# Ten one-hot fields in the first step, and a last turn shared by three issuing engines

## The edit

The first step computes all five units, so no tile has a gathered quad of one-hot fields, and 4 of the 260 gathers go. The new unit (0, 4) is placed before (1, 2), and tables 8 and 9 are split earlier for it. In the last tile, GpSimd issues two of the eight transfers to DRAM (`turn_pool`) and two of the seven back (`z_pool`); SyncE and ScalarE issue three each out, and three and two back.

```diff
-FIRST_UNITS = 4
-FIRST_NQ = NQ + 1
-FIRST_ORDER = ((0, 0), (1, 0), (0, 1), (0, 2), (1, 1), (0, 3), (1, 2), (1, 3), (1, 4))
-FIRST_PLACES = (3, 4, 5, 0, 1, 2, 3, 4, 5)
+FIRST_ORDER = ((0, 0), (1, 0), (0, 1), (0, 2), (1, 1), (0, 3), (0, 4), (1, 2), (1, 3), (1, 4))
+FIRST_PLACES = (2, 3, 4, 5, 0, 1, 2, 3, 4, 5)
...
-    if tile < 2:
-        quads.append((NV + UNIT * FIRST_UNITS, UNIT * (UNITS - FIRST_UNITS)))
-    elif tile == TILES - 1:
+    if tile == TILES - 1:
...
         @block.gpsimd
...
+            for h in range(2):
+                pool.wait_ge(gram_kept[h], GBANKS // 2 * TILES)
+            pool.wait_ge(z_in[1], Z_DMAS * 16 * (STEPS - 1))
+            for s in range(1, S4, 2):
+                src, to = strip_out(1, s)[1]
+                pool.dma_start(to, src).then_inc(turn_pool, 16)
+            pool.wait_ge(turn_out[1], TURN_DMAS * 16 * STEPS - 32)
+            pool.wait_ge(turn_pool, 32)
+            for src, to in z_back(TILES - 1)[DQ + 1:]:
+                pool.dma_start(to, src).then_inc(z_pool, 16)
...
         @block.scalar
...
             chunk(7)
             make(0, 3)
             keep_unit(1, 1)
+            keep_quad(1, 0)
+            chunk(8)
+            make(0, 4)
+            keep_unit(0, 3)
+            keep_quad(1, 1)
+            chunk(9)
             make(1, 2)
-            keep_unit(0, 3)
-            keep_quad(0, 4)
-            chunk(8)
-            keep_quad(1, 0)
+            keep_unit(0, 4)
+            keep_quad(1, 2)
             make(1, 3)
             keep_unit(1, 2)
             keep_gram(0)
-            chunk(9)
-            keep_quad(1, 1)
+            keep_quad(1, 3)
             make(1, 4)
             keep_unit(1, 3)
-            keep_quad(1, 2)
+            keep_gram(1)
             make(2, 0)
             keep_unit(1, 4)
-            keep_quad(1, 3)
-            keep_quad(1, 4)
-            keep_gram(1)
...
         @block.vector
...
             makes_of(5, 3, DVE_FILLS)
-            makes_of(6, 0, DVE_FILLS)
-            makes_of(7, 0, 2)
+            chunk(8)
+            makes_of(6, 0, 3)
+            chunk(9)
+            makes_of(6, 3, DVE_FILLS)
+            makes_of(7, 0, DVE_FILLS)
+            makes_of(8, 0, 2)
             keep_bank(0, 0)
-            makes_of(7, 2, 4)
+            makes_of(8, 2, 4)
             keep_bank(0, 2)
-            chunk(8)
-            makes_of(7, 4, DVE_FILLS)
-            makes_of(8, 0, 2)
-            chunk(9)
-            makes_of(8, 2, DVE_FILLS)
-            makes(2, 0, 3)
+            makes_of(8, 4, DVE_FILLS)
+            makes_of(9, 0, 4)
             keep_bank(1, 0)
-            makes(2, 3, 5)
+            makes_of(9, 4, DVE_FILLS)
             keep_bank(1, 2)
-            makes(2, 5, BUFS)
+            makes(2, 0, BUFS)
...
         @block.tensor
...
             unit(1, 1)
+            quad(1, 0)
             unit(0, 3)
-            quad(0, 4)
-            quad(1, 0)
+            quad(1, 1)
+            unit(0, 4)
+            quad(1, 2)
             unit(1, 2)
             products(0)
-            quad(1, 1)
+            quad(1, 3)
             unit(1, 3)
-            quad(1, 2)
+            products(1)
             unit(1, 4)
-            quad(1, 3)
-            quad(1, 4)
-            products(1)
```

More of the change, by code:

```diff
@@ L46 @@
 PIECES = ((0, OH_P // 16 * 16), (OH_P // 16 * 16, OH_P))
-FIRST_UNITS = 4
-FIRST_NQ = NQ + 1
 RING = 8
-assert UNIT * (UNITS - FIRST_UNITS) <= QF
-FIRST_ORDER = ((0, 0), (1, 0), (0, 1), (0, 2), (1, 1), (0, 3), (1, 2), (1, 3), (1, 4))
-FIRST_PLACES = (3, 4, 5, 0, 1, 2, 3, 4, 5)
+FIRST_ORDER = ((0, 0), (1, 0), (0, 1), (0, 2), (1, 1), (0, 3), (0, 4), (1, 2), (1, 3), (1, 4))
+FIRST_PLACES = (2, 3, 4, 5, 0, 1, 2, 3, 4, 5)
 AHEAD = 4
@@ L173, in tower_kernel @@
         h2_made = sem("h2_made")
+        turn_pool = sem("turn_pool")
+        z_pool = sem("z_pool")
         w3_done = sem("w3_done")
@@ L286, in gather @@
                         out=rows[m % RING][:, i, :], out_offset=None,
-                        in_=gathered[GATHERED.index(f)] if f in GATHERED else oh_tables[OH_FIELDS.index(f)],
+                        in_=gathered[GATHERED.index(f)],
                         in_offset=bass.IndirectOffsetOnAxis(ap=idx[:, m, i:i + 1], axis=0),
@@ L331, in spread @@
                 for s in range(S4 // 2 if tile == TILES - 1 else S4):
-                    for src, to in strip_out(u, s):
+                    for src, to in strip_out(u, s)[:1 if tile == TILES - 1 and s % 2 else 2]:
                         sp.dma_start(to, src).then_inc(turn_out[u], 16)
@@ L339, in fetch_z @@
                     sp.wait_ge(w1_done, 2 * (t - 1))
-                sp.wait_ge(turn_out[u], TURN_DMAS * 16 * (tile // 2 + 1))
-                for src, to in z_back(tile)[:DQ] if tile == TILES - 1 else z_back(tile):
+                if tile < TILES - 1:
+                    sp.wait_ge(turn_out[u], TURN_DMAS * 16 * (tile // 2 + 1))
+                else:
+                    sp.wait_ge(turn_out[u], TURN_DMAS * 16 * STEPS - 32)
+                    sp.wait_ge(turn_pool, 32)
+                for src, to in z_back(tile)[:DQ - 1] if tile == TILES - 1 else z_back(tile):
                     sp.dma_start(to, src).then_inc(z_in[u], 16)
@@ L353, in store_tail @@
                 sp.dma_start(out.rearrange("b o -> o b")[:, a:a + TILE], y_sb[HALF_P * u:HALF_P * u + 1, :]).then_inc(y_out, 16)
-            sp.dma_start(idx[:, 0:FIRST_NQ, :], ids_g[:, 0:FIRST_NQ, :]).then_inc(idx_in[0], 16)
+            sp.dma_start(idx[:, 0:NQ, :], ids_g[:, 0:NQ, :]).then_inc(idx_in[0], 16)
             for n in range(AHEAD):
@@ L360, in _ @@
             load_chunk(4)
-            sp.dma_start(idx[:, FIRST_NQ:, :], ids_g[:, FIRST_NQ:, :]).then_inc(idx_in[1], 16)
+            sp.dma_start(idx[:, NQ:, :], ids_g[:, NQ:, :]).then_inc(idx_in[1], 16)
             load_x(0)
@@ L370, in _ @@
             load_chunk(9)
+            load_ids(*FIRST_ORDER[9])
             for dst, src in ((b1_sb, b1), (b2_sb, b2), (w3_sb, w3)):
@@ L586, in _ @@
             for s in range(S4 // 2, S4):
-                for src, to in strip_out(1, s):
+                for src, to in strip_out(1, s)[:1 if s % 2 else 2]:
                     act.dma_start(to, src).then_inc(turn_out[1], 16)
             tail_layer1(0)
-            act.wait_ge(turn_out[1], TURN_DMAS * 16 * STEPS)
-            for src, to in z_back(TILES - 1)[DQ:]:
+            act.wait_ge(turn_out[1], TURN_DMAS * 16 * STEPS - 32)
+            act.wait_ge(turn_pool, 32)
+            for src, to in z_back(TILES - 1)[DQ - 1:DQ + 1]:
                 act.dma_start(to, src).then_inc(z_in[1], 16)
@@ L811, in tail_z @@
             def tail_z(u):
-                pe.wait_ge(z_in[u], Z_DMAS * 16 * STEPS)
+                if u:
+                    pe.wait_ge(z_in[1], Z_DMAS * 16 * STEPS - 32)
+                    pe.wait_ge(z_pool, 32)
+                else:
+                    pe.wait_ge(z_in[0], Z_DMAS * 16 * STEPS)
                 for n in range(N1):
```

## The computation

```python
# B = 2048 items, 26 tables with rows of D = 128 floats
e = jnp.stack([tbl_f[ids[:, f]] for f in range(26)], axis=1)        # (B, 26, 128)
combined = jnp.concatenate([e, x[:, None, :]], axis=1)              # (B, 27, 128)
interact = jnp.einsum('bfd,bgd->bfg', combined, combined)           # (B, 27, 27)
z = interact[:, triu_i, triu_j]                                     # 351 pairs
h = jnp.concatenate([z, x], axis=1)                                 # (B, 479)
h = jnp.maximum(h @ W_top1 + b_top1, 0.0)                           # 512
h = jnp.maximum(h @ W_top2 + b_top2, 0.0)                           # 256
y = h @ W_top3                                                      # (B, 1)
```

## Baseline

| | |
|---|---|
| median of 3 runs | 358.24 us (357.72 to 358.65) |
| the profiled execution | 358.18 us, its span 356.4 us |
| TensorE matmul busy | 331.6 us, 93% of the span |
| VectorE / ScalarE busy | 224.7 us / 152.6 us |
| GpSimd, 260 indirect DMAs (L285) | 249.5 us, first and last start at 4.3 and 331.8 us |
| ScalarE copy of a unit (L435) | mean 798 ns |
| TensorE idle, by its busy time from 36 to 48 us | 0.39 us of 12 |
| TensorE idle, by its busy time from 70 to 95 us | 0.0 us of 25 |
| granted TensorE clock from 320 to 330 us | 0.92 of full |

### Profiler output for the unedited kernel

How to read it: one execution, slowest core, us unless ns; L and a number is a source line. 1 busy time by engine, 2 the same in 40 slices (tenths; PEclk the granted TensorE clock), 3 DMA queues, 4 the chain that set the end, 5 groups by cost and what they waited for, 6 DMA issues and landing times.

```text
span 356.4 us, 9630 instructions
## 1 busy us (share of the span) xinstructions
PE 331.6 (93%) x4052; PEld 311.3 (87%) x4052; DVE 224.7 (63%) x345; ACT 152.6 (43%) x268; POOL 250.3 (70%) x267
## 2 busy tenths in 40 slices
PE   0977998999999999999999999999999998969986
PEld 0977998898999999998999999998999988958875
DVE  5899977961769657792959747793859933200010
ACT  5599876682633223332333323323423233221422
POOL 5777777777777777777777777777777777777200
PEclk9999999999999999999999999999999999969999
DMA  7999326741434335352444424352343224323220
GB/s 184 253 248 223 81 81 195 233 120 53 124 100 129 92 92 133 98 129 54 115 109 123 106 71 137 95 133 68 105 121 111 72 57 134 105 74 106 51 74 1
DMA packets 31457, 40.89 MB, mean 115 GB/s; under 512 B 16911, under 2 KB 23903, under 8 KB 31414
## 3 DMA queue, kind: packets, MB, share of 16 engines
q1 hardware_dynamic: 22259, 22.45, 23.5%
q0 software_dynamic: 8320, 17.06, 18.7%
q10 hardware_dynamic: 835, 0.77, 0.9%
HBM read 32.88 MB, written 7.36 MB: 113 GB/s over the span
## 4 chain that ended last, share of the span: by engine, by line
PE 79%; POOL 8%; DMA 5%; issue 3%; DVE 2%; ACT 1%; ACTq 0%; SPq 0%; DVEq 0%
PE ps_o L730 35%; PE ps_g L775 15%; PE ps_l L799 10%; POOL rows L285 8%; PE ps_t L760 7%; PE ps_l L825 6%; PE ps_l L801 3%; DMA rows<-tbl,idx 3%; PE ps_l L845 1%; DVE onehot L612 1%; DMA idx<-ids_g 1%; DMA turn<-gram 1%; ACT emb L442 1%; PE ps_l L836 1%; DMA z<-turn 1%
## 5 line engine op out<-in xcount | busy, mean ns | idle before, releaser
L285 POOL DMA_INDIRECT rows<-tbl,idx x260 | 249.5, 959 | 81.7 <-issue 76.9
L612 DVE TENSOR_SCALAR onehot<-ids_b,row_of 125x513 fp32r<-125x513 int16 x284 | 188.5, 740 | 13.3 <-PE ps_o L730 11.0
L730 PE MATMUL ps_o<-onehot,tab 125*128 125x256 f32 x1216 | 153.6, 284 | 1.2 <-DVE onehot L612 0.7
L730 PEld LDWEIGHTS ps_o<-onehot,tab 125*128 125x128 f32 x1216 | 146.4, 188 | 2.0 <-issue 0.9
L630 DVE COPY gram<-ps_g 128x432 f32<-128x432 f32 x32 | 19.4, 607 | 89.7 <-PE ps_g L775 88.6
L775 PEld LDWEIGHTS ps_g<-emb 128*54 128x54 f32 x2048 | 56.0, 134 | 9.5 <-ACT emb L442 4.7
L435 ACT COPY emb<-ps_o 128x512 f32<-128x512 f32 x39 | 31.1, 798 | 76.1 <-PE ps_o L730 75.9
L775 PE MATMUL ps_g<-emb 128*54 128x54 f32 x2048 | 59.6, 218 | 3.6 <-ACT emb L442 3.6
L760 PE MATMUL ps_t<-ident,rows 128*128 128x128 f32 x260 | 39.1, 279 | 6.9 <-DMA rows<-tbl,idx 6.5
L442 ACT COPY emb<-ps_t 128x512 f32<-128x512 f32 (+2 forms) x67 | 43.3, 666 | 4.3 <-PE ps_t L760 4.0
L799 PE MATMUL ps_l<-z,w_sb 117*128 117x256 f32 x168 | 40.9, 379 | 0.0
(11 more groups left out here) (32 smaller groups left out, 89.9 us busy)
## 6 DMA issues: line engine op xcount, KB each, us to landing
turn<-gram SPq DMA_DIRECT2D x62, 91.1 KB
ids_b<-ids_oh SPq DMA_DIRECT2D x35, 129.0 KB, 3.8
stage<-tbl SPq DMA_DIRECT2D x10, 448.0 KB
rows<-tbl,idx POOLq DMA_INDIRECT x260
z<-turn SPq DMA_DIRECT2D x64, 40.5 KB
turn<-gram SPq DMA_DIRECT2D x62, 21.1 KB
xs<-x SPq DMA_DIRECT2D x8, 128.0 KB, 2.3
z<-turn SPq DMA_DIRECT2D x45, 4.5 KB
```

Source lines behind the costliest of these rows:

```text
L285: nc.gpsimd.indirect_dma_start(out=rows[m % RING][:, i, :], out_offset=None, in_=gathered[GATHERED.index(f)] if f in GATHERED else oh_tabl ...
L612: nc.vector.tensor_scalar(onehot[n % BUFS][0:OH_P, 0:FILL].rearrange("p (a b) -> p a b", a=RUNS), ids_b[0:OH_P, ids_at(t, o), :, 0:RUN], r ...
L730: last = nc.tensor.matmul(ps_o[n % 2][:, j, :], tab[0:OH_P, UNIT * o + j, part, h, :], onehot[m % BUFS][0:OH_P, STEP * j:STEP * (j + 1)], ...
```

## Forecast, written ahead of the run

TensorE was taken to bound the start and long middle, waiting for GpSimd's gathers only near 313 us. Early cost 5.0, less late gain 4.3, plus 0.6 at the end gave 1.3 us slower: 359.5 us, range 357.1 to 361.9.

## Measured

The kernel now needs 1.4% more time.

The change made the kernel slower: 362.49 us (median of 10 runs, 360.77 to 365.25) against 357.86 us before on the same chip (10 runs, 356.34 to 358.65). The ratio is 1.0142, with a 95% interval of 1.0109 to 1.0175.

The account below looks back on a forecast made before the run.

Parts of the forecast that it names:

- last turn: Last tile's transfers: one issue fewer on SyncE and ScalarE saves 0.35 us, GpSimd's come in later; 0.6 us added.
- early cost: Start of the kernel: new unit and wait for table 9, less smaller waits; TensorE reaches the middle about 5 us late.
- late gain: Near 313 us: gather stream ends sooner, TensorE's wait vanishes, products behind it run at full clock; about 4.3 us saved.
- a fall of the granted clock behind the new gap: After TensorE's new 3 us gap at the start: a lower clock would add some 2 us.
- the new gap: Ahead of unit (0, 4): TensorE has nothing to do for about 3 us until table 9's low part is ready.
- the unit without the two narrow quads: Start: the new unit adds 4.03 us of TensorE; the narrow quads' four transposes, under 1.1 us, go.
- smaller waits: TensorE's waits between 54 and 68 us: about 2 us of them go, set against the early cost.
- first cause: Late gain near 313 us: four gathers fewer at 1.24 us end the gather stream 5 us sooner.

Follow-up runs that it names:

- the early split: The whole change, but ScalarE and VectorE split tables 8 and 9 back to back, ahead of the one-hots for unit (0, 4): 358.79 us, ratio to before 1.0010.

## Review

### Why the prediction was wrong

The main cause of the loss against before is the order of work around the last table. ScalarE split table 9 only behind its copies of unit (0, 3) and quad (1, 1), TensorE stood idle for 3.16 us ahead of the new unit, and in the profiled execution the unit behind the gap ran at a lower clock, 5.55 us instead of 4.0. With tables 8 and 9 split one right behind the other, and all else as changed, the kernel took 358.79 us, a ratio to before of 1.0010 (0.9975 to 1.0045), where the whole change had 362.49 us and 1.0142 (1.0109 to 1.0175). On the chip of that run two kernels that keep the late split, the change with its last turn put back and the change with four gathers more, took 362.08 and 361.85 us. The new unit's own 4 us are a cost as well, but they were returned later, where the kernel before waited for its gathers.

The direction, slower, was forecast rightly; the time of 359.5 us was too low, and the range ended 0.6 us below the measured time. The sum was an early cost of 5.0 us, less a late gain of 4.3 us, plus 0.6 us in the last turn: 1.3 us. The profiled execution has 6.62 - 4.82 + 0.70 us, and 1.65 us of low clock at the end: 4.15 us.

- **The clock behind the waits, left out of the sum.** The prediction named a fall of the granted clock behind the new gap as "some 2 us" that would come on top, and then gave it no place in the likeliest case. This is the step that failed. The unit behind the gap took 5.55 us where its neighbour took 4.03, so 1.52 us more. In the last products of the first layer, behind the wait for the last fetch, 24 matmuls took 2.58 + 2.17 us instead of 1.60 + 1.50, another 1.65 us, in a place for which the prediction named no such risk. The two together are 3.17 us of the profiled execution. The ten runs spread over 4.5 us: four with a mean granted clock of 0.995 took 360.77 to 362.62 us, four at 0.986 took 363.70 to 365.25 us. Even the fastest lay 1.3 us above the forecast, so that the clock is not known to be the whole miss of the time.
- **The early cost, put at 5.0 us.** The gap was read rightly: put at 3 us from the two ScalarE copies, the split and VectorE's low part, it measured 3.16 us. The sum around it was careless. Its own terms were 2.9 us for the unit without the two narrow quads, 3 us of gap, less 2 us of smaller waits, and that is 3.9 and not 5. TensorE came 6.62 us late to the products of tile 13: 4.03 us of the unit, 3.16 us of gap and 1.52 us of low clock, less 2.09 us that the narrow quads and the smaller waits gave back, where the prediction's terms had 3.1 us. The smaller waits did not all go: in the new order the second half of the products of tile 1 waits 1.07 us for VectorE's copy into `gram`, and that copy waited 2.64 us for the transfers out of `gram`. Without the low clock the early cost is 5.10 us, and that the 5.0 us come so near is luck, a slip of 1.1 us that made up for waits which stayed.
- **The late gain, put at 4.3 us.** It measured 6.62 - 1.80 = 4.82 us between the products of tile 13 and of tile 15, and the reading of the rows was right: the wait of 2.18 us went and the products behind it fell from 5.68 to 3.60 us. But the prediction gave the four gathers as its first cause, and in the changed kernel they are not. With four further gathers that nothing reads, the step from tile 13 to tile 14 was 11.40 us against 11.38 without them. TensorE was so late that the rows were there anyway. The time, 361.85 us, says less, since that profile lost 1.64 us more ahead of the gap and nothing to the clock.
- **Where the gain went.** The four gathers do have a price. Taken out of the kernel before by themselves, with other rows transposed in their place so that TensorE's work is unchanged, they gave 354.24 us against 357.58 (ratio 0.9914, 0.9885 to 0.9943). But the wait near 313 us, with the low clock behind it, can be saved only once, by fewer gathers or by a later TensorE, and the added unit made TensorE late. With the early split it was 4.25 us late at tile 13, and level with before, 0.08 us early, at tile 15.
- **The last turn, put at 0.6 us.** In the profiled execution it was 2.50 - 1.80 = 0.70 us without the clock. The change alone in the last turn, on the kernel before, took 357.37 us, ratio 1.0002 (0.9963 to 1.0042), and putting the last turn back in the whole change gave 362.08 us. Neither shows an effect, and neither could show one of this size. The traces have the stretch that holds the transfers longer by 0.56 us on average over five executions with GpSimd against three without, which is near the forecast and within what varies from one execution to the next. After the result I took the 1.65 us of low clock there for a cost of GpSimd's transfers; putting the transfers back did not return it in the time.

The Trainium skill, "DMA: Bandwidth & Descriptors", section Specifications, gives a first-byte latency of about 1 us for transfers issued from GpSimd and about 0.6 us for those of SyncE and ScalarE. No run here shows the first byte by itself. In the trace of the change GpSimd's two fetches were issued from 347.01 to 348.20 us, while SyncE's three were out at 347.75 us, and the median of GpSimd's two from issue to landing was 2.4 us.

### What to carry to other kernels

When work moves from a gather stream to TensorE, take two things from the trace first: how long TensorE waits for the stream, with the low clock behind that wait, for that was about all that the removal gave here (2.18 and 2.08 us in the trace, 3.3 us in the time); and what each new matrix operand has to pass on the engine that prepares it. A one-line operation that stands behind copies which themselves wait for TensorE turns into a gap; here it had only to be issued two copies and a pair of one-hots earlier on ScalarE, and three one-hots earlier on VectorE. And a gap of 2 to 3 us on TensorE is to be priced with the lower clock behind it, at its chance, as part of the likeliest case, not as a remark.

### What the runs showed that was not expected

The same gap does not always bring the lower clock. Behind 3.16 us without work the unit took 5.55 us in the change and 4.02 us in a kernel that differs by four gathers that nothing reads; behind 3.18 us, in the change with its last turn put back, it took 5.55 us again. Behind the wait for the last fetch the 24 products ran at full clock after 2.41 us of idle time, in the whole change with four gathers more, whose timeline, 332 to 362 us, has this line:

```profile
350.47 1.58 PE L841 MATMUL ps_o<-z,w_sb 117*128 117x128 f32 x12 [2.41 <-DMA z<-turn]
```

They did so after 2.46 us with the last turn put back, and ran slower after 2.23 us in the profile of the change itself (2.58 us for the first twelve), after 2.56 us with the early split and after 2.83 us with the early split and four gathers more.

So at this length of idle time the length alone does not decide. Of the ten waits of 2.1 to 3.2 us behind TensorE's first start in the eight profiles, seven had a fall behind them, and each fall cost 1.5 to 2.1 us; a single profile can hold one fall more or less than the median. A shorter wait, of 1.73 us, was followed by one too, with 4.46 us for the products of tile 14 instead of 3.60. The falls in the last turn all stand in profiles in which GpSimd issues transfers, three of five, and none in the three without it; that may be chance, and no run here settles it.

The Trainium skill, "TensorE: Matmul & The Clock Gate", Part 1, says that the activity monitor behind the clock is free-running and is not reset when a kernel starts, so that one kernel can behave differently in each run. The runs here agree: ten runs of the changed kernel had mean granted clocks from 0.986 to 0.995.
